# An attention and mixture-of-experts layer on eight cores: own rows and Q first, less of the shared expert ahead of the expert tiles, the routing in two parts

**Trace summary.** The page is one execution under the profiler, slowest core; times in us unless marked ns, Lnnn a source line. Parts: engine busy times, 40 slices in busy tenths (PEclk is TensorE's granted clock), DMA queues, the critical chain, the costliest instruction groups (busy, mean ns, idle before and its releaser), DMA issues.

```text
span 1588.4 us, 25400 instructions; the slowest of 8 cores (1554.3 to 1588.4 us)
## 1 busy us (share of the span) xinstructions
PE 1376.6 (87%) x8207; PEld 689.1 (43%) x8207; DVE 721.0 (45%) x1254; ACT 693.7 (44%) x1084; POOL 382.8 (24%) x419
## 2 busy tenths in 40 slices
PE   2788989899999999999989669999898999997373
PEld 2344444454544544545434324445454555543121
DVE  6465545364546445656558112222222222326657
ACT  6676766574646534555652113333332333320000
POOL 1000000000000011100014324444444445527431
PEclk9899999999999999999999889999999999998887
DMA  9665768699999999984309996865867485749997
GB/s 230 173 133 127 140 134 142 146 145 157 128 135 158 117 112 181 189 187 133 119 36 133 222 283 206 287 196 178 300 201 279 138 298 144 275 136 319 323 336 263
DMA packets 90238, 299.32 MB, mean 188 GB/s; under 512 B 25920, under 2 KB 30272, under 8 KB 79360
## 3 DMA queue, kind: packets, MB, share of 16 engines
q0 software_dynamic: 55408, 176.15, 54.3%
q1 hardware_dynamic: 34704, 121.56, 23.1%
HBM read 483.89 MB, written 116.92 MB: 378 GB/s over the span
## 4 chain that ended last, share of the span: by engine, by line
PE 61%; DMA 22%; DVE 6%; issue 5%; ACT 4%; POOL 1%; DVEq 0%; ACTq 0%; SPq 0%; another core or an unknown queue 0%; POOLq 0%
PE PS_PV L903 13%; PE PS_SE L1280 7%; PE PS_SO L1280 7%; PE PS_PV L1297 7%; PE PS_SO L877 6%; PE PS_SE L877 4%; DMA out<-OVB 4%; DMA OVB<-wup_d,WIDX 4%; PE PS_T L826 3%; PE PS_SE L920 3%; DMA ACC<-qk_img 3%; DMA x_d<-ACC 3%; DMA KV<-wdn_d,WIDX 2%; PE PS_SE L853 2%; DMA PTS<-xrow_d,TOKI 2%
## 5 line engine op out<-in xcount | busy, mean ns | idle before, releaser
L903 PE MATMUL PS_PV<-KV,PTS 128*128 128x512 bf16 x608 | 137.8, 379 | 0.0
L1349 ACT COPY PBF<-PS_T 128x1024 bf16<-128x1024 bf16 x79 | 80.0, 1012 | 128.0 <-PE PS_T L1254 128.0
L655 DVE SCALAR_TENSOR_TENSOR ACC<-ACC,SM,PS_PV 128x1024 f32<-128x1024 f32 x56 | 71.7, 1281 | 113.1 <-PE PS_PV L903 113.1
L1397 DVE COPY Q<-PS_PV 128x512 f32<-128x512 f32 x79 | 54.7, 692 | 143.8 <-PE PS_PV L1297 122.7
L538 POOL DMA_DIRECT2D wup_d<-w_img x32 | 16.8, 524 | 426.0 <-PE PS_SO L877 324.8
L781 ACT COPY PTS<-PS_T 128x1024 bf16<-128x1024 bf16 (+1 forms) x88 | 85.6, 972 | 75.4 <-PE PS_T L890 75.4
L903 PE MATMUL PS_PV<-VP,PTS 128*128 128x512 bf16 x480 | 108.8, 379 | 0.0
L1297 PE MATMUL PS_PV<-KV,STG 128*128 128x512 bf16 x424 | 101.2, 382 | 4.9 <-DMA KV<-wdn_d,WIDX 3.1
L877 PE MATMUL PS_SO<-KV,Q 128*128 128x512 bf16 x432 | 100.1, 385 | 0.0
L1383 DVE TENSOR_TENSOR STG<-STG,PS_SE 128x512 bf16<-128x512 f32 x40 | 27.5, 688 | 147.2 <-PE PS_SE L1280 146.9
L1355 ACT ACTIVATE STG<-PS_SO 128x512 f32<-128x512 f32 x47 | 28.1, 597 | 145.8 <-PE PS_SO L1321 85.7
(11 more groups left out here) (220 smaller groups left out, 2719.0 us busy)
## 6 DMA issues: line engine op xcount, KB each, us to landing
y_d<-Q SPq DMA_DIRECT2D x79, 512.0 KB
wup_d<-w_img POOLq DMA_DIRECT2D x32, 1024.0 KB, 28.1
STG<-x_seq SPq DMA_DIRECT2D x36, 512.0 KB, 13.1
wdn_d<-w_img POOLq DMA_DIRECT2D x16, 1024.0 KB, 28.2
ACC<-x_seq SPq DMA_DIRECT2D x28, 512.0 KB, 13.1
ACC<-x_own SPq DMA_DIRECT2D x19, 512.0 KB, 8.4
x_d<-ACC SPq DMA_DIRECT2D x16, 512.0 KB, 6.6
OVB<-x_d SPq DMA_DIRECT2D x16, 512.0 KB, 8.3
```

The costliest lines, as they stand in the source:

```text
L655: v.scalar_tensor_tensor(acc(m), acc(m), smc(C_ALPHA + N_RS[i] % 3), PS_PV[:, :], ALU.mult, ALU.add).then_inc(s_acc, 1)
L903: op = t.matmul(PS_PV[:, half * 512:(half + 1) * 512], src[:, kt * 128:(kt + 1) * 128], vslice(p, kt, half * 512, 512), start=(kt == 0), s ...
L1349: s.copy(lane2(XT, q, D), PXT).then_inc(s_xte, 1)
L1397: v.tensor_copy(lane2(YS, q, D)[:, 512:1024], PS_PV[:, 512:1024]).then_inc(s_yev, 1)
```

**Timings so far.**

- time, median of 3 runs: 1597.09 us (1591.96 to 1603.52)
- profiled execution, its own time: 1590.17 us
- its span on the slowest core (core 5): 1588.4 us
- spans of the other cores: 1554.3 to 1583.0 us
- TensorE busy: 1376.6 us, 87%
- VectorE busy: 721.0 us, 45%
- ScalarE busy: 693.7 us, 44%
- GpSimd busy: 382.8 us, 24%
- chain that ended last: TensorE 61%, DMA 22%, VectorE 6%, issue 5%, ScalarE 4%
- DMA: 299.32 MB, mean 188 GB/s

**Reference program.**

```python
def attn(x, qk, ov):                      # x: layernormed input (2, 8192, 1024)
    scores = einsum('bsd,de,bte->bst', x, qk, x) / 32.0
    attn = softmax(where(causal, scores, -inf))
    return einsum('bst,btd,de->bse', attn, x, ov)

def ffn(x, gate_w, w1, w2, w3, ws1, ws2, ws3):   # x: layernormed, T x 1024
    scores = softmax(x @ gate_w.T)               # 16 experts in 4 groups
    # the 2 groups with the greatest maximum stay; of their experts the top 4
    # c[t, e] = score of a chosen expert, 0 for the others
    h1 = einsum('td,edi->tei', x, w1); h3 = einsum('td,edi->tei', x, w3)   # i: 512
    y = einsum('tei,eid,te->td', silu(h1) * h3, w2, c)
    z = (silu(x @ ws1) * (x @ ws3)) @ ws2        # shared expert, inner size 1024
    return y + z

x = x + attn(layernorm(x), qk, ov)
x = x + ffn(layernorm(x), ...)
```

**Patch.** The order of the loads is new: own tiles of twelve slots come ahead of most key tiles, and twelve Q units ahead of the first attention step; two buffers of transposed own rows alternate. The Q weights lie in HBM in four contiguous quarters. The expert weights are converted at another pace, all 48 parts within the attention. Eight shared groups and four shared outputs stand ahead of the tiles instead of 16 and 8, all of them behind the drain; the others follow the tiles, in the order of the slots. The choice of the experts is made for 12 slots in the drain and for 4 after it. The scalings of the one-hot tables go to ScalarE and GpSimd, and the token index comes before the weight index. `choose_groups` and `choose_experts` hold the operations of `route_vector` as before, for the slots lo to hi, and are not shown.

```diff
-NEARLY = 16
-NDRAIN = 6
+NEARLY = 8
 NSH = 32
+NFIRST = 12
...
-    return (own[3] + key[7] + key[6] + own[2] + key[5] + own[1] + key[4] + own[0]
-            + key[3] + key[2] + key[1] + key[0])
+    return (own[3] + own[2] + key[7][:4] + own[1] + key[7][4:] + key[6] + own[0]
+            + key[5] + key[4] + key[3] + key[2] + key[1] + key[0])
...
+        while ntr[0] < n_tr - 1:
+            tr(False)
...
-    for n in range(12):
+    for n in range(6):
         load_to(n + 1)
-        while ntr[0] < n - 1:
+        while ntr[0] < min(4, n):
             tr(True)
-    done = 12
+    done = 6
...
-    done = phase(qp[0:4] + s7, 8)
-    done = phase(s6[0:3] + qp[4:5] + s6[3:4] + qp[5:8], 12)
-    done = phase(s5[0:4] + [qp[8], s5[4], qp[9], s5[5], qp[10], qp[11]], 12)
-    done = phase(s4[0:5] + [qp[12], s4[5], qp[13], s4[6], qp[14], s4[7], qp[15]], 12)
+    done = phase(qp[0:12] + s7, 22)
+    done = phase(s6[0:3] + qp[12:13] + s6[3:4] + qp[13:16], 12)
+    done = phase(s5, 8, 2)
+    done = phase(s4, 8, 2)
     for p in (3, 2, 1):
         done = phase(st[p], 8, 2)
 
 
-    for s in range(NSLOT + NDRAIN):
+    for s in range(NSLOT + 6):
         extra = []
         for kind, lag in (("norm2", 5), ("xh", 6), ("xl", 6), ("fin", 2), ("ft", 3), ("ov", 4),
                           ("gate", 6), ("ln2", 4), ("split", 5)):
             if 0 <= s - lag < NSLOT:
                 extra.append((kind, s - lag))
-        if s < NSLOT:
-            unit("qk", P0 + s, NSRC, NSRC, extra)
-        else:
-            unit("sh", s - NSLOT, NSRC, NSRC, extra)
-    out.append(("escore", 0))
-    early = [("sh", i) for i in range(NDRAIN, 13)]
-    early += [("rank", 0), ("sh", 13), ("z", 0), ("sh", 14), ("z", 1), ("sh", 15), ("z", 2),
-              ("z", 3), ("z", 4), ("token", 0), ("z", 5), ("z", 6), ("z", 7)]
+        if s == 19:
+            extra.append(("escore", 0))
+        if 18 <= s < 21:
+            extra.append(("choice", s - 18))
+        unit("qk" if s < NSLOT else None, P0 + s, NSRC, NSRC, extra)
+    out.append(("escore", 1))
+    early = [("sh", 0), ("sh", 1), ("sh", 2), ("rank", 0), ("sh", 3), ("sh", 4), ("sh", 5),
+             ("onehot", 0), ("onehot", 1), ("sh", 6), ("onehot", 2), ("onehot", 3), ("sh", 7),
+             ("z", 0), ("z", 1), ("token", 0), ("token", 1), ("z", 2), ("z", 3)]
...
+                if n in (7, 9):
+                    s.wait_ge(s_wqk[n - 6], 16)
+                if n == 40:
...
+                if k == NSLOT - 2:
+                    s.wait_ge(s_qk, NSTEP)
+                    s.dma_start(TAB, tabd).then_inc(s_tab, 16)
...
-                cols = slice(i * 256, (i + 1) * 256)
-                g.dma_start(blocks(QKB, D)[:, :, cols],
-                            blocks(qk_img, D)[:, :, cols]).then_inc(s_wqk[i], 16)
+                cols = slice(i * 2 * D, (i + 1) * 2 * D)
+                g.dma_start(QKB[:, cols], qk_img[:, cols]).then_inc(s_wqk[i], 16)
...
-                    due = i * 38 // P0 if i <= P0 else 38 + (i - P0) * 6 // 16
+                    due = (i if i <= 20 else 20 + (i - 20) * 2 // 3 if i <= P0
+                           else min(3 * NEXP, 44 + (i - P0) // 2))
...
-                    if i >= 8 and nconv < 3 * NEXP:
-                        convert(nconv)
-                        nconv += 1
-                elif kind == "z" and i < 4:
+                elif kind == "onehot":
+                    for m in range(4 * i, 4 * i + 4):
+                        g.wait_ge(s_oht, i + 1)
+                        part = ONEHOT_M[:, m * 4 * NTILE:(m + 1) * 4 * NTILE]
+                        g.tensor_scalar(part, part, float(m), None, ALU.mult).then_inc(s_ohs, 1)
+                elif kind == "z" and i < 2:
...
+                elif kind == "choice":
+                    (choose_scores, choose_groups, choose_experts)[i](v, 0, NFIRST)
...
-                    if i >= 4:
-                        s.wait_ge(s_x2z[i - 4], 16)
-                    if i in (4, 5):
-                        s.wait_ge(s_x2z[i - 2], 16)
-                    if i == 6:
-                        s.wait_ge(s_ht, NEARLY)
...
+                    s.wait_ge(s_lsub, i + 1)
+                    cols = slice(0, 16 * NFIRST) if i == 0 else slice(16 * NFIRST, 16 * NSLOT)
+                    s.activation(EXPS[:, cols], LOG[:, cols], AF.Exp).then_inc(s_escore, 1)
+                elif kind == "onehot":
+                    s.wait_ge(s_ohm, i + 1)
+                    cols = slice(i * 16 * NTILE, (i + 1) * 16 * NTILE)
+                    s.activation(ONEHOT_T[:, cols], ONEHOT_M[:, cols], AF.Identity,
+                                 scale=TAB[:, T_P:T_P + 1]).then_inc(s_oht, 1)
...
-                        for k in range(2):
-                            wait_copied(t, ("tr", SRC.index(("own", 4 * g + 2 + k))))
-                        if g == 3:
-                            t.wait_ge(s_wqk[0], 16)
+                        first = SRC.index(("own", 4 * g))
+                        wait_all_copied(t, [("tr", first + k) for k in range(4)])
...
+                    t.wait_ge(s_onehot, i + 1)
+                    for j in range(2 * NSLOT * i, 2 * NSLOT * (i + 1)):
...
+        def choose_scores(v, lo, hi):
+            logits = LOG[:, 16 * lo:16 * hi]
+            if lo == 0:
+                v.wait_ge(s_tab, 16)
+                did(v.tensor_copy(UTRI, TAB[:, T_U:T_U + 128]))
+                did(v.memset(ONES, 1.0))
+            wait_copied(v, ("gate", hi - 1))
+            did(v.reduce_max(MX[:, lo:hi], b3(logits, 16), axis=AX.X))
+            after(v)
+            v.tensor_tensor(b3(logits, 16), b3(logits, 16), _bcast(MX[:, lo:hi], 16),
+                            ALU.subtract).then_inc(s_lsub, 1)
...
+        def route_vector(v):
+            S = NSLOT
+            choose_scores(v, NFIRST, S)
+            choose_groups(v, NFIRST, S)
+            choose_experts(v, NFIRST, S)
...
+            v.wait_ge(s_pv, NSTEP)
+            for i in range(4):
+                cols = slice(16 * i, 16 * (i + 1))
+                v.tensor_tensor(b3(ONEHOT_M, NTILE)[:, cols],
+                                _bcast(PF[:, K:2 * K][:, cols], NTILE),
+                                view(TAB[:, T_J:T_J + NTILE], (0, 16), (1, NTILE)),
+                                ALU.is_equal).then_inc(s_ohm, 1)
+            for i in range(2):
+                cols = slice(32 * i, 32 * (i + 1))
+                v.tensor_tensor(b3(ONEHOT_R, 128)[:, cols],
+                                _bcast(PF[:, 2 * K:3 * K][:, cols], 128),
+                                view(TAB[:, T_R:T_R + 128], (0, 32), (1, 128)),
+                                ALU.is_equal).then_inc(s_onehot, 1)
...
+            v.tensor_copy(TOKI[:, :], TOKF[:, 0:NTILE]).then_inc(s_place, 1)
...
+            v.tensor_copy(WIDX[:, :], EXPF).then_inc(s_place, 1)
...
+            g.wait_ge(s_place, 1)
+            rows(0)
+            rows(1)
             g.wait_ge(s_place, 2)
             g.wait_ge(s_tok, 1)
-            rows(0)
             up(0)
-            rows(1)
             up(1)
             down(0)
             rows(2)
             up(2)
             down(1)
-            for i in range(4, 8):
+            for i in range(2, 4):
...
+            def shared_out(m):
+                c, k = m // 4, m - 4
+                if m % 4 == 0:
+                    t.wait_ge(s_a, late(8 * c + 7) + 1)
+                if k < 2:
+                    t.wait_ge(s_yea, NTILE)
+                    t.wait_ge(s_yev, NTILE)
+                    t.wait_ge(s_ate, NTILE)
+                else:
+                    t.wait_ge(s_zadd, k - 1)
                 for ich in range(8):
-                    q = late(8 * c + ich)
-                    t.wait_ge(s_a, q - 1)
-                    for which, wbuf in ((0, SW1), (1, SW3)):
-                        for dch in range(8):
-                            op = t.matmul(ph(q, which),
-                                          wbuf[:, dch * D + ich * 128: dch * D + (ich + 1) * 128],
-                                          xf(dch, c), start=(dch == 0), stop=(dch == 7))
-                        op.then_inc(s_h, 1)
-                t.wait_ge(s_a, late(8 * c + 7) + 1)
-                for tt in range(4):
-                    k = 4 * (c - 2) + tt
-                    if k < 2:
-                        t.wait_ge(s_yea, NTILE)
-                        t.wait_ge(s_yev, NTILE)
-                        t.wait_ge(s_ate, NTILE)
-                    else:
-                        t.wait_ge(s_zadd, k - 1)
-                    for ich in range(8):
-                        for hf in range(2):
-                            op = t.matmul(pz(k)[:, hf * 512:(hf + 1) * 512],
-                                          ht(c, ich, tt * 128, 128), sw2(ich, hf * 512, 512),
-                                          start=(ich == 0), stop=(ich == 7))
-                    op.then_inc(s_zl, 1)
+                    for hf in range(2):
+                        op = t.matmul(pz(k)[:, hf * 512:(hf + 1) * 512],
```

(147 more changed lines are left out.)

213 lines of the change are left out of this document (73 added, 140 removed).

**Outcome.** Run time went up by 2.1%.

The changed kernel takes 1.0211 times the time of the kernel before (95% interval 1.0171 to 1.025), about 34 us more, where 34 us less had been forecast. Its four undisturbed executions took 1623.49 to 1645.22 us; the ratio leaves out two others (1712.40 and 1797.75 us), in which the cores of one die showed a lower granted clock, while the median of all six, 1637.32 us, holds them.

What follows compares the result with a forecast made beforehand. The prediction took the front as bound by loads, then TensorE, the middle as waiting for the routing, the tail as bound by DMA. Front, middle and tail: 1597 - 22 - 22 + 8 = 1561 us; predicted 1563, range 1540 to 1587.

Steps and rivals of the forecast that it cites:

- the earlier conversions: First 240 us, front: converting expert weights earlier loads the DMA engines more there, which should stay hidden; no cost was counted.
- the strongest way to the other side: Rival: tail turns TensorE-bound, all 41 us showing, and delayed key tiles cancel the front's gain; about 1603 us, no separate chance.
- the front: First 240 us: new load order and twelve early Q units win back 22 of 63 us of TensorE idle time.
- the middle: Around 860 to 960 us: earlier routing, shared units moved behind the tiles, fewer row additions competing with gathers; 22 us gained.
- the moved work: Twelve of 24 shared units of 3.47 us, 41 us, move behind the tiles; most should fit into the tail's idle time.
- The routing: Between attention and tiles: expert choice moved into the drain, two scalings off VectorE, later expert index; about 20 us earlier.
- The tail: From 1440 us to the end, DMA-bound: eight slots need 10.4 us against about 9.2 us each; 8 us lost.

**Why the prediction was wrong.**

1561 us were forecast (the likeliest case 1563, range 1540 to 1587) and the kernel took 1.0211 times the time before, about 34 us more.

**The main cause is the new pace of the weight conversions,** which GpSimd's DMA queue makes in HBM while the attention runs. One conversion of 1 MB was due at each of the first twenty attention steps, where before it was two in three steps. With the pace of before put back through the whole attention, its last five conversions made behind it, and everything else of the change kept, the kernel took 0.9997 times the time before (0.9954 to 1.004). So the pace is the whole of the measured loss, and the rest of the change, which had been forecast to gain 36 us, is worth nothing that stands clear of the interval (7 us faster to 6 us slower). The last PV product, with which TensorE ends the attention, moved from 807.9 to 774.0 us (median of the cores; 778.2 before). The new pace put alone into the old kernel cost 1.1% (ratio 1.0114, 1.0036 to 1.0191). The mechanism shows in the traces: by 240 us core 5 has issued 12 conversions instead of 9 (8 with the pace put back), the key rows that it loads into `ACC` between 180 and 320 us land after 58.7 us (11.7 before, 22.0 with the pace put back), single loads of 39.42 and 44.53 us stand on the chain of core 1, and TensorE on core 5 does 57.29 us of work between 240 and 320 us instead of 75.05, at a granted clock of 0.87 (78.45 us at 1.00 with the pace put back). The Trainium skill ("DMA: Bandwidth & Descriptors", section "Issuing engines are not separate DMA queues") says that transfers issued by ScalarE, SyncE or GpSimd all run on the same 16 DMA engines and interleave there; the trace agrees, since loads issued by SyncE slowed with conversions issued by GpSimd.

**The step that failed first** was the sentence that the earlier conversions load the DMA engines more but should stay hidden. The forecast had set a DMA share of 0.71 over the first 240 us against the queue, but not the price of a conversion. The trace of before held a warning: from 320 to 560 us the share was 0.99 to 1.00 at the old pace. Yet the share alone would not have told: TensorE was kept fed in that stretch (78.28 to 80.00 us busy in each 80 us), and with the old pace put back also at 0.93 from 240 to 320 us. What tells is how long the loads take against what the buffers hold in advance. Delayed key tiles were named only on the strongest way to the other side, as costing no more than the 22 us that the front would gain. That way was priced at about 1603 us, which its own terms do not give: 1597 less 22 for the middle plus the whole 41 us of the moved work is 1616, and with 12.5 instead of 9.2 us for eight slots it is 1601. Slower by over 1% had a chance of 6%.

**The front gained 2 us, not 22.** It was taken that twelve Q units would fill TensorE's idle time. The Q matmuls did start earlier (on core 5 at 26.2 us instead of 38.3), but the first attention step went from 71.8 to 106.0 us. In 240 us core 5 does 176.22 us of TensorE work in the changed kernel, 171.81 with the old pace put back and 177.06 before. With the old pace put back TensorE reaches the first output product of the attention at 597.6 us, against 600.0 before; that is all that the new order gained there. The units changed places; the rate did not rise. From 40 to 80 us ScalarE is busy for 34.20 of 40 us, so the normalising and copying of each tile may be the bound there; that is not shown, since no run varied it.

**The routing became longer, not 20 us shorter.** The token index followed the last product of the attention after 122.9 us instead of 108.7. The failed step is that two scalings could leave VectorE, for ScalarE and GpSimd, at no cost; it was GpSimd's that cost. Sixteen scalings of 128x316 took 25.85 us on GpSimd, 3.56 us when put back on VectorE and 2.51 us in the kernel before, and on GpSimd they stood ahead of two shared products for which TensorE waited 25.00 us. With them on VectorE the token index followed the attention after 106.1 us instead of 122.9, and the tiles began 16.7 us earlier; the time by ratio was 1.0152 against 1.0211, with intervals that overlap. Even so the index is only 2.6 us closer to the attention than before. The stretch behind the drain did get shorter (from the last gate group to the index 54.9 us, 63.5 before), but the drain itself, now with three quarters of the expert choice in it and without shared groups, got longer: the last gate group follows the last PV product after 51.3 us (45.2 before). Why it did is not shown. And with the scalings on VectorE TensorE still waits 8.60 us for a product of GpSimd before the first of the two shared outputs that stand ahead of the token matmuls.

**The middle gain was there, but had a price.** From the last PV product to the first tile the kernel before needs 131.2 us; with early conversions and the scalings on VectorE it is 113.2 us, 18 us less, near the 22 forecast, but not by the way that was forecast: the token index gave 2.6 us of it, and 15.4 us come from the first tile following the index after 7.1 us instead of 22.5. The old kernel with the new pace alone has 12.1 us there, so the early end of the conversions gives most of that. That the size came near is luck. In these runs it could not be had together with the old pace: then, with the scalings on VectorE, the first row gather waits 20.11 us for the last conversion, the stretch is 125.3 us, and the time is 0.9969 times that before (0.9909 to 1.0029). And with the last ten conversions in the last sixteen attention steps, the time from the first output (OV) product, in the fifth of these steps, to the last PV product grew by 21 to 23 us (198.8 and 201.2 us, 178.2 before). None of the three places tried for the conversions, early, late in the attention or behind it, left both gains standing.

**The tail was better than forecast.** Eight us of loss were expected from the moved shared work. Between the medians over the cores of the last down matmul and of the end lie 169.2 us after and 167.8 before; on core 5 TensorE is busy for 101.27 us in a stretch of 120 us, against 73.49, at a clock of 0.93 instead of 0.83, and the DMA share stays at 0.99. That agrees with the reading that this stretch is bound by DMA: the 41 us of moved TensorE work cost about 1 us here, and up to 7 us in the other runs with this order (167.8 to 174.5 us).

**The tiles in between took longer, and no term of the sum had them.** From the first tile to the last down matmul the kernel before needs 490.3 us and the changed one 504.3, and every other run here lies above the kernel before as well (492.3 to 505.8 us), even the old kernel with nothing but the new pace (505.8). With the pace put back exactly the first tile came 5.8 us earlier than in the kernel before, and the stretch took 5.3 us more. There is one profile of each kernel, so a part of this may be chance; nothing here shows its cause. It means that an earlier first tile was not passed on to the end in full.

What stays open besides: how late the attention ends varies between the cores of one run of the changed kernel (799.0 to 821.5 us), and which cores are late changes from run to run. Nothing here shows why.

**What to carry to other kernels.**

Background transfers need a price in DMA time per item, held against the time of the step that each goes into. A mean share of 0.7 says nothing of a burst, and a share near 1.00 does not say by itself that anybody waits; compare how long the loads in the foreground take to land, stretch by stretch. Before work is moved to an idle engine, ask which instructions stand behind it in that engine's program, and who waits for them. An early start is worth only what the next gate lets through: list every wait ahead of the first consumer.

**What the runs showed of the hardware.**

- The same scaling of 128x316 bf16 elements took 222 ns on VectorE (3.56 us for 16; 157 ns, 2.51 us for 16, in the kernel before) and on GpSimd of core 5 a median of 997 ns. Four of the sixteen took longer, up to 4614 ns, and make the first eight take 17.32 us instead of 8.53. Those four are the ones that began while VectorE was busy with operations on two inputs, the last of its compares into the one-hot tables and the one behind them (until 891.5 us); no run separates the two. The Trainium skill ("GPSIMD Engine Reference", section "3.1 Elementwise — side-by-side cycle accounting") gives 2293 ns on VectorE against 4497 ns on GpSimd for an addition of two inputs of 2048 fp32 elements, a ratio of 1.96; for this small one-input bf16 operation the traces show 4.5 (997 against 222 ns).
- TensorE's granted clock in the starved stretch, 240 to 320 us, was 0.87 of full speed on average (core 5), and 1.00 where it was kept fed. Behind a wait the matmuls were slower: on core 1 the first PV group of 16 after the load of 39.42 us took 5.38 us, the later groups 3.45 us.
- A load of 512 KB of key rows into `ACC` landed after 13.1 us with conversions at the old pace, and after 32.7 us with the new one (medians over the execution, cores 5 and 1), though core 5's rate from 240 to 320 us was the same (144 and 143 GB/s).
- The DMA share does not tell whether TensorE starves. On core 5, from 240 to 320 us, TensorE was busy for 57.29 us at a share of 0.99 and for 59.88 us at 0.88 (new pace, new and old order of loads), but for 78.45 us at 0.93 (old pace, new order); in the kernel before it was busy for 80.00 us of 80 at a share of 1.00 (400 to 480 us).
